# Where the pieces of the build matmuls stand between the score pairs of an attention kernel

## The chip, the cores and the metric

The kernel runs on the 8 cores of one Trainium2 chip, four cores to each of its two dies. A core has five engines that run side by side and wait for each other by semaphores: TensorE (PE; its weight loads are PEld), VectorE (DVE), ScalarE (ACT), GpSimd (POOL) and SyncE (SP), which issues DMAs. The time is that of the slowest core, in device microseconds (us), the median of several runs. Matmul results land in PSUM, which has 8 banks of 128 partitions x 512 f32.

## The reference

The input x has 2 sequences of 8192 tokens with 1024 features. Cut to what matters:

```
xn   = layernorm(x)
h    = layernorm(xn)                             # inside the attention
c_q  = h @ w_down_q.T ; c_kv = h @ w_down_kv.T   # 512 wide
q    = rope(c_q @ w_up_q.T) ; k = rope(c_kv @ w_up_k.T) ; v = c_kv @ w_up_v.T   # 16 heads of 64
attn = softmax(q @ k.T / 8)                      # over all 8192 keys
s    = attn @ v @ w_out.T + xn
g    = silu(xn @ base_w.T + base_b + LoRA experts(xn), gated by a router)
out  = x + s * g
```

## The kernel before, in words

Each core owns 2048 queries of one sequence and walks over all 8192 keys of it. Attention is cut into 256 visits, each of one group g of two heads, one block of 1024 keys b and one chunk of 512 queries c; a visit has 8 tiles, so there are 2048 tiles in all, numbered i. Tile i has four steps:

- its score pair (QK, line 734): two matmuls of 64 rows each, side by side in the array, that write two PSUM banks. There are only two such sets of banks, one for even tiles and one for odd, so pair i waits until the exponential of tile i - 2 has been taken (line 730)
- its exponential (EX, line 795): one ScalarE instruction over 128 x 1024 scores that writes `probs`
- for an even and an odd tile together, the values (AV, line 757: two rows of four matmuls of 32 columns each, four side by side) and the sums (line 768: four more such matmuls, against a selecting column), which read the `probs` of both tiles
- after the last tile of a visit, a DVE addition of the visit's result into `accU` (SP, line 900).

Everything else on TensorE is build work: transposes of the normalised rows (T), the down projections (C, CQ), the up projections (Q, K, V), the router and gating (RL, GT), the base product (FB) and the output projection (O). A unit of it is 4 to 9 matmuls (line 717, or transposes at line 673), which accumulate in one of the three PSUM banks 4, 6 and 7; these are shared with the results of the visits. The planner `_plan` cuts units into pieces of one matmul and puts them between attention steps. It keeps a list of units with due times, and at every second tile gives out as many pieces as are needed to meet every due time (`need`, `credit`).

`_plan` writes one list of steps, and each engine's program walks through that list and takes the steps that are its own. So the order in that list is the order on each engine's queue. At tile i the planner adds, in this order: steps put off to this tile (`later`), EX of tile i, the score pair of tile i + 2, DMA loads that have become possible, and then, at odd i, AV with its sums and, after a visit, SP; at even i, the build pieces. On TensorE there are thus two gaps between score pairs: one behind the pair of an even tile, and one behind the pair of an odd tile. In what follows these are the even gap and the odd gap, and a round is two tiles with both gaps.

Some steps hang on the end of a unit: its eviction by DVE (E); three tiles after an FB unit a tanh on ScalarE (TH, line 831), which stands in ScalarE's queue between two exponentials; the first O unit of a query chunk is held back until 28 tiles after the chunk's last visit (line 390), and waits on line 663 for the chunk's normalised output (AO, line 932).

Of the kernel before, what the change touches and what calls it, by code (L numbers as in the profile page):

```python
# [205 lines left out]
def _plan():  # L206
# [88 lines left out]
    def matmul(now):  # L295

        nonlocal pos, sub, spent
        unit = todo[pos][0]
        if unit[0] == "GT" and sub == 0:
            pull(("GE", unit[1]), ("GM", unit[1]))  # L300
        last = plan[-1]
        if last[0] == "U" and last[1] == unit:
            plan[-1] = ("U", unit, last[2], sub + 1)
        else:
            add(("U", unit, sub, sub + 1))
        spent += COST.get(unit[0], 1.0)
        sub += 1
        if sub == COUNT[unit[0]]:
            pos, sub = pos + 1, 0
            finish(unit, now)  # L310
# [17 lines left out]
    def loads(i):  # L328
        nonlocal loaded, qloaded
        while (loaded < len(LOADS) and data_ready(loaded) and  # L330
               (loaded < 3 or 8 * (LOAD_LAST[loaded - 3] + 1) + 1 <= i)):
            add(("KL", loaded))
            add(("VL", loaded))
            loaded += 1
        while qloaded < NV and (qloaded < QR or 8 * (qloaded - QR + 1) <= i):
            _, g, c = VIS[qloaded]
            if ("Q", c, g // 2, 1) not in done_in_plan:
                break
            if qloaded // 8 > i // 8 / 8 + 1e9:
                break  # L340
            add(("QL", qloaded))
            qloaded += 1
# [6 lines left out]
    for i in range(NP):  # L349
        v, k = divmod(i, 8)  # L350
        for step in later.pop(i, []):
            add(step)
        add(("EX", i))
        if i + 2 < NP:
            if (i + 2) % 8 == 0:
                assert LOAD_OF[(i + 2) // 8] < loaded, (i, loaded)
                assert (i + 2) // 8 < qloaded
            add(("QK", i + 2))
        loads(i)
        if i % 2:  # L360
            add(("AV", i // 2))
            if k == 7:
                add(("SP", v))
                if VIS[v][0] == NB - 1 and VIS[v][1] == NG - 1:
                    c = VIS[v][2]
                    ready[c] = i
                    add(("SC", c))
                    add(("S1", c))
                    if c < NCH - 1:
                        later.setdefault(i + 5, []).append(("RC", c))  # L370
                        for g in range(NG):
                            later.setdefault(i + 10 + 2 * g, []).append(("AO", c, g))
                        for j in range(4):
                            for hf in range(2):
                                todo.append((("O", 4 * c + j, hf), i + 28 + 60))
                                total += 8
                                cost.append(total)
                        if c == 0:
                            later.setdefault(i + 16, []).append(("XG", 0))
                            later.setdefault(i + 16, []).append(("XG", 1))  # L380
        else:
            need = 0.0
            for n in range(pos, len(todo)):
                unit, due = todo[n]
                left = max(1.0, (due - i) / 2)
                need = max(need, (cost[n] - spent) / left)
            credit = min(credit, 1.0) + need
            while pos < len(todo) and credit > 0:
                unit = todo[pos][0]
                if unit[0] == "O" and (i < ready[unit[1] // 4] + 28):  # L390
                    break
                before = spent
                matmul(i)
                credit -= spent - before
# [21 lines left out]
def build_nc():  # L416
# [128 lines left out]
    def bank_bf(n):  # L545
        return psb[:, 1024 * n:1024 * (n + 1)]

    plan, units, nrope = _plan()
    uidx = {u: n for n, u in enumerate(units)}

# [813 lines left out]
```

## Time and profile before

| | before |
|---|---|
| median of 3 runs | 2486.36 us (2485.33 to 2489.9) |
| profiled execution | 2482.73 us |
| span of its slowest core, core 0 | 2480.9 us |
| spans of the eight cores | 2467.0 to 2480.9 us |
| granted TensorE clock, mean | 0.946 to 0.951 |
| PE busy | 2087.1 us (84%) |
| ACT busy | 2023.0 us (82%) |
| DVE busy | 897.7 us (36%) |
| POOL busy | 498.6 us (20%) |

The profile is of one execution on its slowest core; its span is what lies between that core's first and last instruction. A busy share sums the durations of instructions and counts overlapped time once. A matmul's duration includes the time that its results need to leave the array, so PE can look busy while the next matmul could already start; the starts of matmuls tell more than their durations. The "granted clock" is the share of TensorE's full clock that the throttle let through. In the chain of work that ended last, ACT has 47% and PE 27%.

### The profile page before, as it was taken

The numbers are of one execution on the slowest core, as the hardware profiler recorded it, in microseconds if no ns is written. First come the engines' busy times: TensorE is split into PE (matmuls) and PEld (weight loads), VectorE is DVE, ScalarE is ACT, GpSimd is POOL, SyncE is SP. The second block draws the span as 40 slices with busy tenths as digits, with TensorE's granted clock in tenths as the row PEclk, the third lists the DMA queues.
The fourth block names the chain that finished last, engine by engine and source line by source line (L and its number), as shares of the span: only waits on it lengthen the run. The fifth ranks groups of instructions, "written<-read, shape, count | busy, mean of one in ns | idle before, by whom it ended". The sixth has DMA issues, their size and how long they took to land.

```text
span 2480.9 us, 51982 instructions; the slowest of 8 cores (2467.0 to 2480.9 us)
## 1 busy us (share of the span) xinstructions
PE 2087.1 (84%) x19109; PEld 628.1 (25%) x19440; DVE 897.7 (36%) x1586; ACT 2023.0 (82%) x2181; POOL 498.6 (20%) x370
## 2 busy tenths in 40 slices
PE   1698999999999999999999999998898895738532
PEld 1222332232232222223223222222222221212111
DVE  3464543343343343333343332333222221223223
ACT  0067898999999999999999999998999896638420
POOL 4323322141132123123113112010000000211122
PEclk9899999999999999999999999999999998879766
DMA  8434446222232222232222224221212132434333
GB/s 173 125 109 144 114 130 166 80 95 74 69 97 80 70 84 84 70 90 86 68 77 86 61 69 91 90 70 44 76 58 68 49 97 91 143 118 140 129 101 101
DMA packets 143025, 233.50 MB, mean 94 GB/s; under 512 B 33984, under 2 KB 72896, under 8 KB 141760
## 3 DMA queue, kind: packets, MB, share of 16 engines
q1 hardware_dynamic: 104416, 169.32, 22.1%
q0 software_dynamic: 38368, 60.85, 9.8%
q8 instruction: 166, 2.72, 0.5%
q14 instruction: 75, 0.61, 0.1%
HBM read 179.70 MB, written 59.90 MB: 97 GB/s over the span
## 4 chain that ended last, share of the span: by engine, by line
ACT 47%; PE 27%; DMA 10%; issue 6%; DVE 5%; SPq 3%; POOL 1%; another core or an unknown queue 0%; DVEq 0%; ACTq 0%; POOLq 0%
ACT probs L795 46%; PE ps L717 8%; PE ps L734 8%; PE ps L757 7%; DMA rope<-r_h 5%; PE ps L768 3%; DMA x_r<-xb 1%; DVE wdkv L1068 1%; POOL h_r L1245 1%; SPq L1223 1%; PE ps L673 1%; SPq L1163 1%; SPq L1100 1%; DMA wkv<-g_h 1%; DMA k_r<-k_h 1%
## 5 line engine op out<-in xcount | busy, mean ns | idle before, releaser
L795 ACT ACTIVATE probs<-ps 128x1024 bf16<-128x1024 f32 x2048 | 1991.0, 1022 | 251.4 <-PE ps L734 233.2
L734 PE MATMUL ps<-q_r,k_r 64*128 64x512 bf16 x4096 | 806.4, 390 | 72.5 <-ACT probs L795 39.9
L757 PE MATMUL ps<-probs,v_r 128*32 128x512 bf16 x8192 | 637.9, 388 | 35.7 <-DVE wkv L1080 31.6
L734 PEld LDWEIGHTS ps<-q_r,k_r 64*128 64x128 bf16 x4096 | 198.3, 92 | 923.6 <-issue 918.8
L768 PE MATMUL ps<-probs,zselt 128*32 128x512 bf16 x4096 | 403.2, 383 | 2.7 <-DVE rope L911 2.7
L1245 POOL TENSOR_SCALAR h_r<-x_r,st,rr 128x1024 bf16<-128x1024 f32 x64 | 242.0, 3782 | 226.2 <-PE ps L673 202.8
L900 DVE TENSOR_TENSOR accU<-ps,accU 128x512 f32<-128x512 f32 x224 | 154.4, 689 | 362.8 <-PE ps L757 361.9
L757 PEld LDWEIGHTS ps<-probs,v_r 128*32 128x32 bf16 x8192 | 124.6, 94 | 272.8 <-issue 272.8
L1274 POOL DMA_DIRECT2D k_h<-rope x128 | 89.2, 700 | 505.6 <-DVE rope L1025 490.0
L1037 DVE CAST vst<-ps 128x512 bf16<-128x512 f32 x128 | 88.0, 691 | 273.8 <-PE ps L717 218.8
L717 PE MATMUL ps<-x_r,xhT 128*128 128x512 bf16 x228 | 71.8, 423 | 134.6 <-DVE xhT L932 102.4
L717 PE MATMUL ps<-wkv,ckv 128*128 128x512 bf16 x440 | 136.6, 387 | 18.9 <-ACT probs L795 12.1
L717 PE MATMUL ps<-xhT,wdkv 128*128 128x512 bf16 x429 | 132.3, 386 | 21.1 <-DVE xhT L984 11.2
L717 PE MATMUL ps<-ckv,wkv 128*128 128x512 bf16 x436 | 137.2, 389 | 12.6 <-ACT probs L795 11.1
L768 PEld LDWEIGHTS ps<-probs,zselt 128*32 128x32 bf16 x4096 | 111.8, 98 | 117.2 <-issue 8.5
L1318 POOL TENSOR_SCALAR wkv<-wkv,st,own 128x512 f32<-128x512 f32 x32 | 67.4, 2107 | 345.6 <-DMA wkv<-g_h 345.6
L1282 POOL DMA_DIRECT2D v_h<-vst x64 | 49.1, 767 | 365.6 <-DVE vst L1037 357.6
L1011 DVE TENSOR_TENSOR rope<-ps,trig 128x512 bf16<-128x512 f32 x80 | 55.3, 691 | 133.9 <-PE ps L717 113.3
L1015 DVE TENSOR_TENSOR rope<-ps,trig 128x512 bf16<-128x512 f32 x80 | 55.2, 690 | 118.7 <-PE ps L717 95.7
L864 DVE BATCH_NORM_STATS2 bst<-x_r 128x6 f32<-128x512 f32 x128 | 79.4, 678 | 27.4 <-DMA x_r<-xb 27.4
L1000 DVE TENSOR_SCALAR ckv<-ps,vecs 128x512 bf16<-128x512 f32 x64 | 48.4, 756 | 112.2 <-PE ps L717 100.1
L1309 POOL DMA_DIRECT2D g_h<-wdkv x32 | 17.3, 542 | 352.6 <-DVE wdkv L963 342.3
(81 smaller groups left out, 942.8 us busy)
## 6 DMA issues: line engine op xcount, KB each, us to landing
x_r<-xb SPq DMA_DIRECT2D x64, 512.0 KB, 3.7
q_r<-q_h SPq DMA_DIRECT2D x256, 128.0 KB, 2.6
k_r<-k_h SPq DMA_DIRECT2D x112, 256.0 KB, 3.9
v_r<-v_h SPq DMA_DIRECT2D x112, 256.0 KB, 4.0
k_h<-rope POOLq DMA_DIRECT2D x128, 128.0 KB, 4.3
v_h<-vst POOLq DMA_DIRECT2D x64, 256.0 KB, 2.9
g_h<-wdkv POOLq DMA_DIRECT2D x32, 256.0 KB, 2.3
rope<-r_h SPq DMA_DIRECT2D x32, 256.0 KB
```

The costliest lines, as they stand in the source:

```text
L717: return e.matmul(bank(b), lhs, rhs, start=first, stop=last)
L734: mm = e.matmul(bank(2 * (i % 2) + h), k_r[64 * h:64 * (h + 1), ko:ko + 128], q_r[64 * h:64 * (h + 1), qo:qo + 512], start=True, stop=True)
L757: mm = e.matmul(bank(b)[32 * t:32 * (t + 1), :], v_r[:, vo + 32 * t:vo + 32 * (t + 1)], probs[:, po:po + 512], start=(k == 0), stop=(k == 7))
L768: mm = e.matmul(bank(5)[32 * t:32 * (t + 1), :], zsel[:, 31 - row:63 - row], probs[:, po:po + 512], start=(d == 0), stop=(d == NP // 2 - 1 ...
L795: ins = e.activation(probs[:, p:p + 1024], ps[:, s:s + 1024], AF.Exp, scale=0.125)
L864: ins = e.bn_stats(bst[:, 12 * j + 6 * q:12 * j + 6 * q + 6], x_ring(t)[:, 512 * q:512 * (q + 1)])
L900: e.tensor_tensor(dst, src, dst, ALU.add).then_inc(sem["spl"], 1)
L1011: e.tensor_tensor(rope[:, 0:512], bank(b), cos, ALU.mult)
L1037: e.tensor_copy(dv, bank(b).rearrange("p (g c) -> p g c", c=128)).then_inc(sem["unitE"], 1)
L1245: e.tensor_scalar(h_ring(t), x_ring(t), st[:, 2 * t:2 * t + 1], rr[:, t:t + 1], ALU.subtract, ALU.mult).then_inc(sem["hD"], 1)
L1274: e.dma_start(out=dst, in_=rope[:, so:so + 512]).then_inc(sem[f"rs{n % 2}"], 16)
L1318: e.tensor_scalar(ep_buf(2, n), ep_buf(0, n), st[:, 2 * t:2 * t + 1], own[:, 32 + t:33 + t], ALU.subtract, ALU.mult).then_inc(sem["xnD"], 1)
```

## The change

In the planner the branch that gives out build pieces was the `else` of the test for an odd tile. It becomes a test for an odd tile of its own, which stands behind the first:

```
                         if c == 0:
                             later.setdefault(i + 16, []).append(("XG", 0))
                             later.setdefault(i + 16, []).append(("XG", 1))
-        else:
+        if i % 2:
             need = 0.0
             for n in range(pos, len(todo)):
                 unit, due = todo[n]
...
```

So the pieces stand in the odd gap, behind the values and sums (and behind SP in the list), and the even gap holds none: there the score pair of an odd tile follows the pair of an even tile at once in TensorE's queue. The number of pieces, the units and their order, the due times and the instructions of every engine stay as they are; what hangs on the end of a unit (E, the steps put off by 3 and 5 tiles) moves with it by one tile.

## Rows read from the trace of the kernel before

**Rows 1.** Windows, all engines: busy us (instructions), granted clock, DMA share, GB/s.

```profile
800.00:1000.00 200.00, 194.47 (x1856) 57.75 (x1890) 79.09 (x134) 198.17 (x212) 47.54 (x32) 1.00 0.27 79
```

**Rows 2.** Windows of line 795 alone: ACT busy us (exponentials), granted clock, DMA share, GB/s.

```profile
630.00:1634.00 1004.00, 990.77 (x1025) 1.00 0.28 79
1698.00:2058.00 360.00, 306.30 (x321) 0.96 0.21 68
2058.00:2160.00 102.00, 62.17 (x66) 0.82 0.36 116
```

**Rows 3.** Timeline of PE, one round with two pieces: start us, us, line, matmuls.

```profile
1001.53 0.39 PE L734 MATMUL ps<-q_r,k_r 64*128 64x512 bf16 x2
1001.86 0.60 PE L717 MATMUL ps<-wkv,ckv 128*128 128x512 bf16 x2
1002.39 0.39 PE L734 MATMUL ps<-q_r,k_r 64*128 64x512 bf16 x2
1002.71 0.62 PE L757 MATMUL ps<-probs,v_r 128*32 128x512 bf16 x8
1003.15 0.39 PE L768 MATMUL ps<-probs,zselt 128*32 128x512 bf16 x4
1003.48 0.39 PE L734 MATMUL ps<-q_r,k_r 64*128 64x512 bf16 x2
...
1004.34 0.39 PE L734 MATMUL ps<-q_r,k_r 64*128 64x512 bf16 x2
```

**Rows 4.** Timeline of ACT, the same round: start us, us, exponentials.

```profile
1000.94 2.05 ACT L795 ACTIVATE probs<-ps 128x1024 bf16<-128x1024 f32 x2
...
1001.96 1.02 ACT L795 ACTIVATE probs<-ps 128x1024 bf16<-128x1024 f32 x1
...
1002.88 1.02 ACT L795 ACTIVATE probs<-ps 128x1024 bf16<-128x1024 f32 x1
```

**Rows 5.** Timeline of PE, a round with three pieces.

```profile
301.68 0.39 PE L734 MATMUL ps<-q_r,k_r 64*128 64x512 bf16 x2
302.00 0.82 PE L717 MATMUL ps<-xhT,wdkv 128*128 128x512 bf16 x3
302.76 0.39 PE L734 MATMUL ps<-q_r,k_r 64*128 64x512 bf16 x2
...
303.84 0.39 PE L734 MATMUL ps<-q_r,k_r 64*128 64x512 bf16 x2
```

**Rows 6.** Timeline of PE, rounds without pieces; in brackets the idle time before, its releaser.

```profile
2070.18 0.39 PE L734 MATMUL ps<-q_r,k_r 64*128 64x512 bf16 x2
...
2070.93 0.39 PE L734 MATMUL ps<-q_r,k_r 64*128 64x512 bf16 x2 [0.36 <-ACT probs L795]
...
2071.25 0.61 PE L757 MATMUL ps<-probs,v_r 128*32 128x512 bf16 x8
...
2071.69 0.39 PE L768 MATMUL ps<-probs,zselt 128*32 128x512 bf16 x4
...
2072.01 0.39 PE L734 MATMUL ps<-q_r,k_r 64*128 64x512 bf16 x2
...
2072.76 0.39 PE L734 MATMUL ps<-q_r,k_r 64*128 64x512 bf16 x2 [0.36 <-ACT probs L795]
...
2073.85 0.39 PE L734 MATMUL ps<-q_r,k_r 64*128 64x512 bf16 x2
```

**Rows 7.** Timeline of ACT, the same rounds: start us, us, exponentials.

```profile
2070.61 1.09 ACT L795 ACTIVATE probs<-ps 128x1024 bf16<-128x1024 f32 x1
...
2070.61 2.00 ACT L795 ACTIVATE probs<-ps 128x1024 bf16<-128x1024 f32 x2
...
2071.53 2.00 ACT L795 ACTIVATE probs<-ps 128x1024 bf16<-128x1024 f32 x2
```

**Rows 8.** Timeline of PE and ACT around the first O unit of chunk 0.

```profile
2103.16 0.39 PE L734 MATMUL ps<-q_r,k_r 64*128 64x512 bf16 x2
...
2123.58 1.49 PE L717 MATMUL ps<-x_r,xhT 128*128 128x512 bf16 x3 [20.03 <-DVE accU L900]
...
2125.65 1.02 ACT L795 ACTIVATE probs<-ps 128x1024 bf16<-128x1024 f32 x1 [20.97 <-PE ps L734]
```

**Rows 9.** Timeline of ACT: a tanh between exponentials; in brackets the idle time before.

```profile
2032.90 7.58 ACT L795 ACTIVATE probs<-ps 128x1024 bf16<-128x1024 f32 x8
2041.03 0.63 ACT L831 ACTIVATE wdkv<-wdkv 128x512 f32<-128x512 f32 x1 [0.55 <-DVE wdkv L1068]
2041.57 8.49 ACT L795 ACTIVATE probs<-ps 128x1024 bf16<-128x1024 f32 x9
```

**Rows 10.** Groups by line: busy us, mean ns; idle before, by releaser.

```profile
L795 ACT ACTIVATE probs<-ps 128x1024 bf16<-128x1024 f32 x2048 | 1991.0, 1022 | 251.4 <-PE ps L734 233.2
L734 PE MATMUL ps<-q_r,k_r 64*128 64x512 bf16 x4096 | 806.4, 390 | 72.5 <-ACT probs L795 39.9 <-DMA k_r<-k_h 19.8 <-DMA q_r<-q_h 10.4
```

More of the change, by code:

```diff
@@ L380, in _plan @@
                             later.setdefault(i + 16, []).append(("XG", 1))
-        else:
+        if i % 2:
             need = 0.0
```

## The prediction

> **What bounds the kernel now.** I read the windows first, to find the stage that fills the time. From 630 to 1634 us the core takes 1025 exponentials in 1004 us [rows 2], 0.98 us a tile or 1.96 us a round, and in such a stretch both ACT (198.17 of 200 us) and PE (194.47) look full [rows 1]. Busy shares can't say which of the two sets the pace, so I went to the starts in the timeline. In one round of that stage PE starts the even pair at 1001.53, two pieces at 1001.86, the odd pair at 1002.39, the values at 1002.71, the sums at 1003.15, the next even pair at 1003.48 [rows 3]. The steps are 0.33 + 0.53 + 0.32 + 0.44 + 0.33 = 1.95 us. Does any pair wait for an exponential? The even one of this round starts at 1001.96, 0.43 behind its pair, and lasts 1.02 [rows 4], so its banks are free at 1002.98; the next even pair starts at 1003.48. The odd one ends at 2.88 + 1.02 = 1003.90; the next odd pair starts at 1004.34. Both pairs come 0.4 to 0.5 us after their banks are free: the round is one unbroken line of matmuls, and PE sets the pace at 1.94 us. ACT could be quicker: an odd exponential starts 0.92 after an even one (1001.96, 1002.88) [rows 4], and two such steps are 1.84. It loses the other 0.1 waiting for the even pair.
>
> Where the planner gives no pieces, the round is another one. Even pairs start at 2070.18, 2072.01 and 2073.85, 1.83 apart, and every odd pair stands behind 0.36 us of idle time that an exponential ends [rows 6]. Here a loop through both engines sets the pace, and the reader should follow it, because it is the one that the change lengthens. The exponential of an odd tile starts at 2071.53 and ends at 2070.61 + 2.00 = 2072.61 [rows 7]; the odd pair that writes into its banks starts 0.15 later, at 2072.76; the next even pair 1.09 later, at 2073.85, because values and sums lie between [rows 6]; its exponential starts 0.43 after it (2070.18 to 2070.61); the odd exponential 0.92 after that (2070.61 to 2071.53) [rows 6, 7]. From one odd exponential to the odd one two rounds on: 1.08 + 0.15 + 1.09 + 0.43 + 0.92 = 3.67, half of it 1.83. This is the round that was measured. The odd gap lies in this loop; the even gap does not, as an even exponential starts early enough to be done before the next even pair. In the stage with two pieces the same loop gives (1.02 + 0.15 + 1.09 + 0.43 + 0.92) / 2 = 1.81, under the 1.94 of PE, and so it doesn't show.
>
> **The change part by part.** *The pieces in the odd gap.* Behind the sums the first piece can start 0.33 later (what a pair takes there, and what a piece takes behind a pair), and from the first of two pieces to the next pair it is 0.53 [rows 3]. The odd gap from pair to pair grows from 1.09 to 0.32 + 0.44 + 0.33 + 0.53 = 1.62. The loop becomes 1.02 + 0.15 + 1.62 + 0.43 + 0.92 = 4.14, a round of 2.07. I take 1.02 for the exponential, not 1.08, since ACT will have a pause before each even one, as in rows 4. No row shows a piece behind the sums, so this price is bounded: at the least the array takes a piece like one more row of sums, 0.22 (half of 0.44), gap 1.51, round 2.02; at the most 0.33, as the other changes of shape cost; I take 0.33, since sums and pieces have different shapes as sums and pairs have.
>
> *The even gap without pieces.* PE's own line gets shorter. Two pairs stand behind each other with no other shape between; the second could start about 0.22 after the first. PE would need 0.22 + 1.62 = 1.84 for a round, 0.10 less than now. That is what the change has to give, and the loop of 2.07 lies over it: the odd pair will start 2.07 - 1.62 = 0.45 after the even one, 0.23 later than it could. Behind it in PE's queue stand the values, the sums, the pieces and the next even pair; for that pair ACT waits, 2.07 - 1.94 = 0.13 a round.
>
> *Rounds by the number of pieces.* I counted them in the planner's list of the kernel before, with its own weights (a transposition is a quarter): 825 gaps with about two pieces, 116 with three, 38 with four, 12 with more, 14 with one, 18 with none. One more piece is 0.22 on PE: with three, the round is 303.84 - 301.68 = 2.16 and the gap 302.76 - 302.00 = 0.76 [rows 5]. In the loop it counts half. Two: 2.07 - 1.943 = +0.127, times 825 = +104.8. Three: 2.18 - 2.16 = +0.02, +2.3. Four: the loop gives 2.29, PE 2.28, now 2.38: -0.09, -3.4. Above four PE decides: -0.10, -1.2. One: 1.96 against 1.84, +1.7. None: nothing changes. Sum +104.2.
>
> *Ends of units moved by a tile.* The first O unit of chunks 0 to 2 blocks PE until the normalised output is there: 20.03 us, and ACT stands for 20.97 [rows 8]. The order of DMAs and DVE behind that wait stays. The unit now comes at the odd tile before, so one exponential less is done under the wait: 3 x 0.92 = +2.8. On the other hand some 25 two-piece rounds of chunks 1 and 2 lie ahead of such a wait and are hidden by it: -3.2. The tanh waits 0.55 for its eviction and takes 0.63 of ACT's queue [rows 9], 32 times, the cause of 360 us for 321 exponentials in that stage [rows 2]. It will stand before an even exponential, with the unit's end 0.76 later in its round; by the loop each is late by about 1.1, as now. Bounds: 0.5 either way, 16 us; I take +3. Evictions on DVE keep their order (79 of 200 us busy [rows 1]). The stores that POOL issues behind them, and SP's loads of keys and values that wait for those, come one tile, 1 us, later at most; line 181 has these units due 24 tiles ahead of their use. They cost nothing as long as a load lands in those 24 tiles.
>
> Sum: 104.2 + 2.8 - 3.2 + 3 = +107 us on the profiled execution, whose time is 2482.73 and whose span is 2480.9. The median of the runs is 3.6 above that execution: 2486.4 + 107 = 2593.
>
> **The rivals.**
> *PE alone decides.* If the odd pair did not have to wait, the round would be PE's 1.84, which ACT can just follow. For it: every step of PE's line in rows 3 is back to back, and a change of shape costs about 0.1 (0.33 where a row of equal shape follows in 0.22). There are four such changes a round now and there would be three. The Trainium skill says the same, TensorEngine Tiling (Array Packing), Key Properties: a change of tiling mode, not of the tile alone, drains the array. By that rule alone the change pays one drain less a round. The trace agrees on the 0.1. The gain would be 0.10 x some 990 rounds = 99 us: 2387. Against it: the odd pair's wait is there in rows 6 with a gap of 1.09 already. The loop falls under 1.84 only if the odd gap is under 3.68 - 2.52 = 1.16, so two pieces would have to cost 0.07 where 0.53 is read.
> *Both meet.* With an odd gap of 1.37 the loop is 1.94 and nothing changes: 2486. The pieces would have to cost 0.28, less than two pitches of 0.22.
> *The piece follows the sums without a change of shape.* The round is 2.02: 825 x 0.075 = +62, three pieces 2.13 (-4), four -4: 2541.
> *More waits in the odd gap.* A unit's first piece that waits for its bank or its input now delays the even pair, which has no slack left; 32 tanh and at most 32 logarithms of the normalisation each late by 0.5 more: 16 + 16, and a wait of 0.19 instead of 0.15 at the odd pair, 0.02 x 825 = 17: 2640 and over.
> *The change doesn't do what it says.* If the due times made the planner bunch pieces, some rounds would have four and others none; the sum of the loop would be about the same, as it is linear in the pieces from two on.
>
> **How the numbers follow.** Loop as priced, 2565 to 2640: 0.70, likeliest 2593. Cheap first piece, 2525 to 2565: 0.09. More waits, above 2640: 0.09. Both meet: 0.04. PE alone: 0.08. A range of 2538 to 2640 leaves out the last three and a part of the second. A measurement of this kernel can tell about 0.2%, 5 us, from no change: faster 0.08, same 0.04, slower 0.88.
>
> **What would show it.** In the windows from 630 to 1634 us, some 965 exponentials instead of 1025. In the timeline of that stage even pairs 2.07 apart; the odd pair 0.45 behind the even one, and 0.15 behind the end of an exponential; pieces 0.33 behind the sums; the odd gap at 1.62. A pair's record lasts 0.39, so 0.06 of idle time a round shows before line 734, and its 39.9 us behind line 795 grow to about 90; ACT's 251.4 before line 795 grow by 0.13 x 825 to some 355 [rows 10]. I am wrong if even pairs come 1.84 apart, if the odd pair starts right behind the even one with no wait, or if the slow rounds are only those in which a unit begins.

## The result and the profile after

The changed kernel takes 2592.4 us (median of 4 runs, 2591.92 to 2595.77) against 2485.85 for the kernel before in the same series: 1.043 times as long, with a 95% interval of 1.0412 to 1.0448. That is +106.5 us; the prediction had +107 and 2593. The profiled execution took 2591.92, its slowest core is core 7. Some executions of these kernels, in which a die ran clearly longer at a lower granted clock, are left out of all times here.

The page of the changed kernel first: the span and the busy times, the slices, and of the chain that ended last the shares by engine.

```profile
span 2590.3 us, 52313 instructions; the slowest of 8 cores (2583.2 to 2590.3 us)
...
PE 2152.7 (83%) x19440; PEld 651.8 (25%) x19440; DVE 888.7 (34%) x1586; ACT 1995.9 (77%) x2181; POOL 498.0 (19%) x370
...
PEclk9899999999999999999999999998999998779676
...
PE 54%; ACT 15%; issue 11%; DMA 11%; DVE 4%; SPq 3%; POOL 1%; DVEq 0%; ACTq 0%; POOLq 0%
```

ACT's share fell from 82 to 77%, with the clock granted as before (a mean of 0.947 against 0.948). For PE the two pages can't be compared: the trace of core 0 before holds 19109 of the 19440 matmuls. Core 7 has all of them in both traces, and there PE's busy time is 2140.3 us (87%) before and 2152.7 (83%) after. So neither engine has much more to do, and both wait more. The shares of the chain turn round (ACT had 47% and PE 27%), though in [rows 3] PE set the pace before; they don't say which engine does. Where the engines wait, the groups by line say (busy us, mean ns, idle before and what ended it); they answer to [rows 10]:

```profile
L795 ACT ACTIVATE probs<-ps 128x1024 bf16<-128x1024 f32 x2048 | 1963.1, 1022 | 374.9 <-PE ps L734 353.2
L734 PE MATMUL ps<-q_r,k_r 64*128 64x512 bf16 x4096 | 753.2, 388 | 172.5 <-ACT probs L795 121.4 <-DMA k_r<-k_h 20.7 <-DMA q_r<-q_h 10.6
```

The exponentials wait longer for the score pairs (374.9 us instead of 251.4), and the score pairs for the exponentials (121.4 instead of 39.9). That fits a loop that runs through both engines; the starts below show it. The window that answers to [rows 2] has 963 exponentials instead of 1025, at the full clock (line 795 alone: ACT busy us, count, clock, DMA share, GB/s):

```profile
630.00:1634.00 1004.00, 926.10 (x963) 1.00 0.26 74
```

The timeline of PE in the same stage, with the odd pair taken out of its merged row by a narrow window, answers to [rows 3]:

```profile
1001.25 0.87 PE L734 MATMUL ps<-q_r,k_r 64*128 64x512 bf16 x4
...
1001.72 0.39 PE L734 MATMUL ps<-q_r,k_r 64*128 64x512 bf16 x2
...
1002.05 0.62 PE L757 MATMUL ps<-probs,v_r 128*32 128x512 bf16 x8
1002.49 0.39 PE L768 MATMUL ps<-probs,zselt 128*32 128x512 bf16 x4
1002.81 0.61 PE L717 MATMUL ps<-ckv,wkv 128*128 128x512 bf16 x2
1003.35 0.81 PE L734 MATMUL ps<-q_r,k_r 64*128 64x512 bf16 x4
...
1005.39 0.87 PE L734 MATMUL ps<-q_r,k_r 64*128 64x512 bf16 x4
```

The odd gap is 1003.35 - 1001.72 = 1.63 us, the piece starts 0.32 behind the sums, the odd pair 0.47 behind the even one. Rounds are 2.10 and 2.04 long, two of them 4.14. The exponentials of the same rounds close the loop:

```profile
1000.56 1.02 ACT L795 ACTIVATE probs<-ps 128x1024 bf16<-128x1024 f32 x1
...
1003.78 1.02 ACT L795 ACTIVATE probs<-ps 128x1024 bf16<-128x1024 f32 x1 [0.16 <-PE ps L734]
...
1003.78 1.94 ACT L795 ACTIVATE probs<-ps 128x1024 bf16<-128x1024 f32 x2 [0.16 <-PE ps L734]
```

An odd exponential starts at 1000.56 and lasts 1.02; the odd pair starts 0.14 behind its end, at 1001.72; the even pair 1.63 later, at 1003.35; the even exponential, which waited for that pair, 0.43 later, at 1003.78; the next odd one 0.92 later (1003.78 + 1.94 - 1.02 = 1004.70). That is one turn of 4.14 us, as 1.02 + 0.14 + 1.63 + 0.43 + 0.92. In another stretch the two rounds are quite unlike, and their sum is the same:

```profile
600.42 0.39 PE L734 MATMUL ps<-q_r,k_r 64*128 64x512 bf16 x2
...
601.10 0.39 PE L734 MATMUL ps<-q_r,k_r 64*128 64x512 bf16 x2 [0.29 <-ACT probs L795]
...
602.72 0.61 PE L734 MATMUL ps<-q_r,k_r 64*128 64x512 bf16 x4
...
604.56 0.39 PE L734 MATMUL ps<-q_r,k_r 64*128 64x512 bf16 x2
```

2.30, then 1.84. The loop goes over two rounds, so there are two loops side by side, and only the sum over two rounds is fixed: in the window from 630 to 1634 us, 394 of 479 sums over two rounds on core 7 lie between 4.13 and 4.16.

By stages, the time from one exponential to a later one in the trace, as the median of the eight cores, with the prediction's own prices for the rounds in it (127 ns for two pieces and so on):

| tiles | before | after | difference | rounds as priced |
|---|---|---|---|---|
| 0 to 256 | 315.5 | 312.7 | -2.8 | -0.9 |
| 256 to 512 | 250.9 | 265.8 | +14.9 | +15.4 |
| 512 to 1472 | 943.3 | 1001.4 | +58.1 | +57.9 |
| 1472 to 1536 | 64.3 | 69.7 | +5.4 | +3.9 |
| 1536 to 1856, base product | 360.3 | 392.4 | +32.1 | +19.7, tanh +3 |
| 1856 to the last | 310.4 | 313.3 | +2.9 | +8.3, chunk ends -0.4 |

The middle is met within 0.5 us in 60. The last two stages are not, +9.4 and -5.0 us off, in opposite directions; so the total is better than its parts.

### The profile page after: what moved, and what is told of

It is laid out like the page before. It is cut to its first block, busy times and chain, and to the rows that moved or that the text cites. A ratio compares the mean times of both kernels' runs of the same rounds, so it can differ in the third digit from the quotient of the medians.

```text
span 2590.3 us, 52313 instructions; the slowest of 8 cores (2583.2 to 2590.3 us)
## 1 busy us (share of the span) xinstructions
PE 2152.7 (83%) x19440; PEld 651.8 (25%) x19440; DVE 888.7 (34%) x1586; ACT 1995.9 (77%) x2181; POOL 498.0 (19%) x370
## 4 chain that ended last, share of the span: by engine, by line
PE 54%; ACT 15%; issue 11%; DMA 11%; DVE 4%; SPq 3%; POOL 1%; DVEq 0%; ACTq 0%; POOLq 0%
PE ps L734 18%; PE ps L717 15%; ACT probs L795 15%; PE ps L757 14%; PE ps L768 6%; DMA rope<-r_h 5%; DMA wdu<-w_dq_t 1%; PE ps L673 1%; DVE wdkv L1068 1%; POOL h_r L1245 1%; SPq L1223 1%; DMA k_r<-k_h 1%; DMA x_r<-xb 1%; SPq L1163 1%; DMA wkv<-g_h 1%
## 5 line engine op out<-in xcount | busy, mean ns | idle before, releaser
L795 ACT ACTIVATE probs<-ps 128x1024 bf16<-128x1024 f32 x2048 | 1963.1, 1022 | 374.9 <-PE ps L734 353.2
L734 PE MATMUL ps<-q_r,k_r 64*128 64x512 bf16 x4096 | 753.2, 388 | 172.5 <-ACT probs L795 121.4
L734 PEld LDWEIGHTS ps<-q_r,k_r 64*128 64x128 bf16 x4096 | 222.7, 93 | 795.8 <-issue 767.5
L717 PE MATMUL ps<-x_r,xhT 128*128 128x512 bf16 x256 | 77.6, 419 | 129.4 <-DVE xhT L932 121.8
L717 PE MATMUL ps<-xhT,wdkv 128*128 128x512 bf16 x512 | 155.1, 388 | 11.4 <-DVE xhT L984 11.4
L717 PE MATMUL ps<-wkv,ckv 128*128 128x512 bf16 x512 | 151.3, 385 | 6.5 <-DVE vst L1037 4.6
L717 PE MATMUL ps<-ckv,wkv 128*128 128x512 bf16 x512 | 153.1, 386 | 1.7 <-DVE rope L1012 1.5
```

The costliest lines, as they stand in the source:

```text
L717: return e.matmul(bank(b), lhs, rhs, start=first, stop=last)
L734: mm = e.matmul(bank(2 * (i % 2) + h), k_r[64 * h:64 * (h + 1), ko:ko + 128], q_r[64 * h:64 * (h + 1), qo:qo + 512], start=True, stop=True)
L795: ins = e.activation(probs[:, p:p + 1024], ps[:, s:s + 1024], AF.Exp, scale=0.125)
```

## The experiments

The theory: a loop through the odd pair, the odd gap, the even pair and two exponentials sets the pace, and it counts only what stands in that gap. The rivals: PE alone decides, by the matmuls and changes of shape that it does; or pieces are bad in the odd gap by their place.

**The pieces of two rounds in every second odd gap.** Same pieces, half as many gaps that hold some, one change of shape fewer in two rounds: five, where the changed kernel has six.

```
-        if i % 2:
+        if i % 4 == 3:
             need = 0.0
...
-                left = max(1.0, (due - i) / 2)
+                left = max(1.0, (due - i) / 4)
```

> The pieces of two rounds stand together in every second odd gap (four pieces, then none); the even gap stays empty. Loop theory: each loop spans two rounds and passes only every second odd gap, so one of the two loops meets all the pieces. Its gap is 0.32 + 0.44 + 0.33 + 0.53 + 0.44 = 2.06, two rounds are 1.02 + 0.15 + 2.06 + 0.43 + 0.92 = 4.58 instead of 4.14: 2.29 a round, +0.22 over the changed kernel in some 825 rounds and more where there are three or four pieces: 2770 to 2830 us. Rival, PE's own line with a price for each odd gap that holds pieces: half as many such gaps and half as many changes of shape, so no slower than the changed kernel: 2540 to 2592 us.

Measured: 1.1503 times the kernel before (1.1454 to 1.1552), 2859 us. PE has one change of shape less to do in two rounds than in the changed kernel (not half as many, as was written ahead of the run), and the kernel is 267 us slower. PE's timeline, with idle time and its releaser:

```profile
1001.53 0.61 PE L734 MATMUL ps<-q_r,k_r 64*128 64x512 bf16 x4
...
1003.13 0.39 PE L734 MATMUL ps<-q_r,k_r 64*128 64x512 bf16 x2 [0.23 <-ACT probs L795]
1004.05 0.39 PE L734 MATMUL ps<-q_r,k_r 64*128 64x512 bf16 x2 [0.52 <-ACT probs L795]
...
1004.81 0.39 PE L768 MATMUL ps<-probs,zselt 128*32 128x512 bf16 x4
1005.13 1.04 PE L717 MATMUL ps<-wkv,ckv 128*128 128x512 bf16 x4
1006.11 0.61 PE L734 MATMUL ps<-q_r,k_r 64*128 64x512 bf16 x4
```

From 1001.53 to 1006.11 are two rounds, 4.58, the number expected. In the round without pieces both pairs wait for exponentials; the loop that meets four pieces holds the other one back. The whole is above the 2830 us that were expected at most. PE alone is out as the rule for this order.

**The pieces of two rounds in every second even gap**, in the order of the kernel before.

```
-        else:
+        elif i % 4 == 0:
             need = 0.0
...
-                left = max(1.0, (due - i) / 2)
+                left = max(1.0, (due - i) / 4)
```

> As the kernel before, with the pieces of two rounds together in every second even gap (four, then none). PE's line alone: two changes of shape fewer in two rounds, 3.69 instead of 3.89, 1.85 a round: about 2405 us. Loop theory: the odd pair behind four pieces comes 1.29 after its even pair, so its exponential starts 0.37 late, and that exponential is in the loop through the next odd pair: 3.98 for two rounds, 1.99 a round against 1.94: some 2520 us.

Measured: 1.027 (1.025 to 1.029), 2553 us. Again there are fewer changes of shape (six in two rounds instead of eight), and the kernel takes more time. Four pieces between the pairs, then none:

```profile
999.63 0.39 PE L734 MATMUL ps<-q_r,k_r 64*128 64x512 bf16 x2
999.95 1.04 PE L717 MATMUL ps<-ckv,wkv 128*128 128x512 bf16 x4
1000.92 0.39 PE L734 MATMUL ps<-q_r,k_r 64*128 64x512 bf16 x2
...
1002.01 0.91 PE L734 MATMUL ps<-q_r,k_r 64*128 64x512 bf16 x4
...
1003.61 0.39 PE L734 MATMUL ps<-q_r,k_r 64*128 64x512 bf16 x2
```

Two rounds are 3.98, as expected; the total is 30 us over the 2520, and 22 of its 67 us over the kernel before lie in the base product stage, which the sum had left out.

**Mirror.** Pieces in the odd gap as in the changed kernel, values and sums moved out of it into the even gap behind.

```
-        if i % 2:
-            add(("AV", i // 2))
+        for d in ([i // 2 - 1] if i % 2 == 0 and i else
+                  [i // 2] if i == NP - 1 else []):
+            add(("AV", d))
+            v, k = divmod(2 * d + 1, 8)
             if k == 7:
...
```

> As the changed kernel, with the values and sums moved from the odd gap into the even gap behind it, one tile later: pieces in the odd gap, values and sums in the even gap. Loop theory: neither gap holds both, the odd gap is 0.86, the loops are 1.7 and 1.81, PE's line with four changes of shape decides again: 1.94 a round, the time of the kernel before within 0.5%. Rival, pieces in the odd gap are bad by their place: the time stays near 2592 us.

Measured: 1.0012 (1.0001 to 1.0023), within 0.3% of the kernel before. The pieces stand where the changed kernel has them, and the loss is gone: tiles 512 to 1472 take 943.2 us, against 943.3 before. Their place is not the cause; that one gap holds both is. Only in the base product stage 7.3 of the 32.1 us stay (367.6 against 360.3), though ScalarE waits 14.6 us for its tanh here as it did before; no run takes these apart. PE's line is unbroken again, 1000.80 to 1002.74 (its line numbers are two higher):

```profile
1000.80 0.39 PE L736 MATMUL ps<-q_r,k_r 64*128 64x512 bf16 x2
1001.12 0.61 PE L719 MATMUL ps<-wkv,ckv 128*128 128x512 bf16 x2
1001.66 0.39 PE L736 MATMUL ps<-q_r,k_r 64*128 64x512 bf16 x2
1001.98 0.61 PE L759 MATMUL ps<-probs,v_r 128*32 128x512 bf16 x8
1002.42 0.39 PE L770 MATMUL ps<-probs,zselt 128*32 128x512 bf16 x4
1002.74 0.39 PE L736 MATMUL ps<-q_r,k_r 64*128 64x512 bf16 x2
```

**Shorter exponentials, in both orders.** The loop holds two steps of ScalarE, PE's line holds none. So a shorter exponential should give the changed order at least all that it lost, and the order before next to nothing.

```
-                ins = e.activation(probs[:, p:p + 1024], ps[:, s:s + 1024],
+                ins = e.activation(probs[:, p:p + 768], ps[:, s:s + 768],
```

The unused quarter of `probs` is set to one at the start. For the changed kernel:

> The changed kernel with exponentials over 768 of the 1024 columns of a tile; the last quarter of each tile's probabilities stays at one and is not computed. Loop theory: an exponential falls from 1.02 to about 0.81 and the step from the even to the odd one from 0.92 to about 0.71, two rounds from 4.14 to 3.72, 1.86 a round, now as PE's line of 1.84: some 2400 us, about 2.5 to 3% under the kernel before with the same short exponentials. Rival, PE pays for pieces in the odd gap by itself: the time stays near 2592 us and above the other short kernel.

And for the kernel before:

> The kernel before with exponentials over 768 of the 1024 columns; the last quarter of each tile's probabilities stays at one and is not computed. Both theories: PE's line of 1.94 a round decides here, ACT does not, so a quarter less of ACT's work gives little: 2465 to 2486 us.

Measured against the kernel before with full exponentials: 0.9716 (0.9698 to 0.9734) in the changed order, 0.9957 (0.9939 to 0.9975) in the order before, that is 2415 and 2474 us. The order of the two is turned round: with an exponential of 0.81 us the change would have been a gain of 2.4%, a little less than expected. The group and the timeline of the changed order:

```profile
L795 ACT ACTIVATE probs<-ps 128x768 bf16<-128x768 f32 x2048 | 1544.0, 807 | 606.2 <-PE ps L734 605.6
...
1001.06 0.61 PE L734 MATMUL ps<-q_r,k_r 64*128 64x512 bf16 x4
1001.60 0.62 PE L757 MATMUL ps<-probs,v_r 128*32 128x512 bf16 x8
1002.04 0.39 PE L768 MATMUL ps<-probs,zselt 128*32 128x512 bf16 x4
1002.36 0.61 PE L717 MATMUL ps<-ckv,wkv 128*128 128x512 bf16 x2
1002.90 0.64 PE L734 MATMUL ps<-q_r,k_r 64*128 64x512 bf16 x4
1003.47 0.62 PE L757 MATMUL ps<-probs,v_r 128*32 128x512 bf16 x8
...
1004.78 0.61 PE L734 MATMUL ps<-q_r,k_r 64*128 64x512 bf16 x4
```

The first round is 1.84, PE's line with three changes of shape: values begin 0.54 behind the even pair, with both pairs back to back. The second is 1.88, and values begin 0.57 behind its even pair. Together they are 3.72, which is the loop as it was expected with short exponentials, and not twice PE's 1.84. So the loop is still there, 0.02 a round above PE's line, and of the 0.10 a round that the change had to give some 0.08 arrive. In the order before, with short exponentials too, odd pairs are 1.94 apart:

```profile
1000.27 0.39 PE L734 MATMUL ps<-q_r,k_r 64*128 64x512 bf16 x2
...
1002.21 0.39 PE L734 MATMUL ps<-q_r,k_r 64*128 64x512 bf16 x2
```

The window from 630 to 1634 us has the full 1024 exponentials of that order when they are short, as when they are long (1025): there ACT decides nothing. Of the 11 us that the whole gains, 8 lie in the base product stage (352.2 against 360.3).

**The tanh one tile later**, in both orders, for the stage with the base product, which lost more than was priced.

```
-            later.setdefault(now + 3, []).append(("TH", n))
-            later.setdefault(now + 5, []).append(("G2", n))
+            later.setdefault(now + 4, []).append(("TH", n))
+            later.setdefault(now + 6, []).append(("G2", n))
```

In the order before:

> The kernel before with the tanh and the step behind it one tile later (four and six tiles after the unit instead of three and five). If ScalarE's wait for the eviction, 0.33 to 0.55 us ahead of each of 32 tanh, is on the path: 10 to 20 us less, 2466 to 2476 us. If only the tanh's own 0.63 us counts: no change.

In the changed order:

> The changed kernel with the tanh and the step behind it one tile later. The stage with the base product lost more than the 0.127 a round that was forecast. If that comes from a longer wait of ScalarE for the eviction, now that the unit ends later in its round: 15 to 30 us less, 2562 to 2577 us. If it comes from the loop alone: within 5 us of 2592.

Measured: 0.9933 (0.9917 to 0.9948), 2467 us, and 1.0354 (1.0339 to 1.0368), 2573 us. The groups of the tanh: the kernel before, the changed one, the kernel before with the later tanh.

```profile
L831 ACT ACTIVATE wdkv<-wdkv 128x512 f32<-128x512 f32 x32 | 20.1, 629 | 14.6 <-DVE wdkv L1068 14.6
```

```profile
L831 ACT ACTIVATE wdkv<-wdkv 128x512 f32<-128x512 f32 x32 | 20.2, 630 | 25.8 <-DVE wdkv L1068 25.8
```

```profile
L831 ACT ACTIVATE wdkv<-wdkv 128x512 f32<-128x512 f32 x32 | 20.2, 631 | 0.0
```

The wait had grown by the change, from 14.6 to 25.8 us, and the later tanh saves 19 us in the changed order, as a longer wait would have it. But it saves 17 in the order before too. In the stage, tiles 1536 to 1856, the distance of the two orders is 392.4 - 360.3 = 32.1 us with the early tanh and 372.5 - 339.6 = 32.9 with the late one. The expected number came, and the reason that stood with it falls: the grown wait does not explain the extra loss.

The kernel before with the later tanh is also the fastest of all here that compute the whole, not told apart from the one with the tanh two tiles later below.

**A short tanh**, both with the later place. The next reason tried: the tanh's own 0.63 us lies in the loop in the changed order, and is partly covered by ACT's slack in the order before.

```
-                e.activation(th, u_ring(n), AF.Tanh, scale=0.5
+                e.activation(th[:, 0:64], u_ring(n)[:, 0:64], AF.Tanh, scale=0.5
```

> The kernel before with the later tanh, and that tanh over 64 of its 512 columns (the rest of its result is left stale and is not computed). In this order ACT has some slack: about 0.1 ahead of an even exponential and 0.29 behind the odd one, which covers 0.39 of the tanh's 0.63 us. Only 0.24 x 32 = 8 us can go: 2460 to 2468 us, against 2467 with the full tanh.

> The changed kernel with the later tanh, and that tanh over 64 of its 512 columns (the rest of its result is left stale and is not computed). If the base stage's extra loss in the changed order comes from the tanh's own time, which here lies in the loop with no slack over it: about 0.4 us less for each of 32, 10 to 14 us, 2559 to 2563 us, and the distance to the kernel before with the same tanh shrinks from 105 us to about 98. If it has another cause (evictions, the router's steps): both fall alike and the distance stays at 105.

Measured: 0.9891 (0.9873 to 0.9908) and 1.0307 (1.0284 to 1.0329), 2457 and 2561 us; the first is 3 us under the range that was expected. The distance of the totals, 105 us with the full tanh and 104 now, is too coarse to tell 98 from 105. The stage is finer: the tanh went from 0.63 to 0.26 and 0.25 us, the stage from 339.6 to 334.8 (-4.8) in the order before and from 372.5 to 360.4 (-12.1) in the changed one. The distance there shrinks from 32.9 to 25.6, by 7.3 where 7 were expected; these are the medians of eight cores in one execution each, and the cores of one execution lie at most 3.5 us apart. So the tanh's own time is dearer in the changed order, and explains some 7 of the 13 us that the rounds leave over (32.9 - 19.7); the other 6 stay open. A candidate that no run tests is the router's step on ScalarE (line 823), 16 times 0.49 us, most of it in this stage: its wait grew from 1.7 to 6.4 us by the change.

**The tanh two tiles later**, order before, to test that slack from the other side (the offsets are 5 and 7).

> The kernel before with the tanh two tiles later, ahead of an odd exponential again, its eviction long done. By the slack of 0.29 behind the odd exponential alone, 0.34 of each tanh stays on the path instead of 0.24: about 3 us more than with the tanh one tile later, 2470 us. If only the wait for the eviction counted: the same 2467 us.

Measured: 0.9926 (0.9904 to 0.9947), 2466 us, not told apart from the tanh one tile later. In the stage it takes 343.2 against 339.6 us, +3.6 with 3 expected; this is one execution each and a hint only.

## Where the prediction was right and where it missed, step by step

- *PE sets the pace before.* Right: shorter exponentials leave the round at 1.94 and take 0.4% from the kernel, most of it in the base product stage.
- *The loop of 4.14 over two rounds.* Right, and shown three ways: two rounds are 4.14 after, 4.58 with four pieces in one gap, and 3.72 with short exponentials, each as the sum of one turn gave it ahead of the run. The mirror shows that the gap's content counts and not the place of the pieces.
- *The price of the first piece behind the sums*, which no row of before had: 0.33 taken, 0.32 measured, so the cheap first piece is out, and with it a time of 2541.
- *A change of shape costs about 0.1.* Right: a row starts 0.32 behind one of another shape and 0.22 behind one of its own. With short exponentials, which bring the loop to 0.02 above PE's line, every second round is 1.84 instead of 1.94. In the changed kernel this did not decide the time. The Trainium skill, TensorEngine Tiling (Array Packing), Key Properties, says that a change of tiling mode drains the array; the trace agrees, with 0.32 against 0.22.
- *More waits in the odd gap.* They did not come: on core 7 PE's idle time ahead of the pieces (line 717) is 161 us before and 159 after, and 4.14 is the rule for two rounds, not for those alone in which a unit begins.
- *Even pairs 2.07 apart.* Only their mean is. 2.10 and 2.04, or 2.30 and 1.84, were not foreseen.
- *ACT's idle time to about 355, line 734's wait to about 90.* Measured 374.9 and 121.4: direction right, both too small.
- *The tanh term, +3.* Mis-sized: the base product stage lost 32.1 us where 19.7 + 3 was the sum, some 9 us more. The step took each tanh to be late by 1.1 in either order, its wait and its own 0.63 together. What the runs show instead is that its own time costs more in the changed order, some 7 us in 32; the rest stays open.
- *The chunk ends and the last stage, +8.3 - 0.4.* Mis-sized the other way: +2.9 was measured. Nothing was run on it, but the traces show where it lies. The pause of ACT at the first O units grew by 1.8 us where 2.8 was taken. And from tile 1920 to 1944 and from 1984 to 2008 the changed kernel is 1.0 and 1.6 us faster, though its rounds there hold pieces. In either stretch the values wait for DVE, mostly in two waits of 14 to 17 us together before, in one of 16 to 18 after. Why is open.

The last two cancel in part. On the profiled executions the difference is +109.2 us where the sum was +107; the median of 2592.4 lies still nearer to 2593 because it is 0.5 us above its profiled execution and not 3.6, as was assumed. That the total fits within 1 us is luck; that the stages from tile 256 to 1472 fit (73.0 us where 73.3 was priced) is not.

## What to carry to other kernels

Before moving work in a full queue, look for the loop of buffers that passes the place: add up one turn of it (pair, gap, pair, exponential, exponential), divide by the rounds it spans, and compare it with the engine's own line. Work moved between two gaps need cost nothing on the engine, and here even saved it a change of shape, and may still fall into a loop, where it counts in full for the turn and more when it is bunched (4.58 us for two rounds instead of 4.14); a stretch of the same trace where the moved work is missing shows whether such a loop is there and how far below the pace it lies. A wait on a third engine that stands in a busy queue, as the tanh's for DVE here, can be worth one tile's delay: 0.67% of this kernel for a change of two numbers.

## What the runs showed of the hardware that was not expected

Two such loops side by side keep the phase that they happen to have: rounds of 2.30 and 1.84, or of 2.10 and 2.04, and others between them, alternate for whole stretches in the same kernel, as a rule with the same sum of 4.14. A single round read from the timeline would have given any time from 1.84 to 2.30.
